# Cross-attention on eight cores: the combined value weight is made first, and the projections then follow as audio, text, text

**Trace summary.** The page is one execution under the profiler, slowest core; times in us unless marked ns, Lnnn a source line. Parts: engine busy times, 40 slices in busy tenths (PEclk is TensorE's granted clock), DMA queues, the critical chain, the costliest instruction groups (busy, mean ns, idle before and its releaser), DMA issues.

```text
span 132.7 us, 1653 instructions; the slowest of 8 cores (130.0 to 132.7 us)
## 1 busy us (share of the span) xinstructions
PE 118.8 (89%) x559; PEld 98.2 (74%) x559; DVE 92.0 (69%) x155; ACT 79.8 (60%) x160; POOL 57.3 (43%) x56
## 2 busy tenths in 40 slices
PE   7529999999999999998999999999999999999500
PEld 7427888888888787767888888888888888878400
DVE  0249858999999989995666742699944594225970
ACT  4045615998799799945239962492082963675700
POOL 2000000030878130389970333969459202966920
PEclk9965899999999999999999999999999999999965
DMA  4899999207978350000600000000002200021245
GB/s 114 100 377 360 263 306 350 109 0 206 352 182 297 79 242 0 0 0 0 233 4 0 0 5 0 0 0 2 0 5 79 79 0 0 0 112 46 79 103 134
DMA packets 5911, 14.00 MB, mean 105 GB/s; under 512 B 784, under 2 KB 1552, under 8 KB 5520
## 3 DMA queue, kind: packets, MB, share of 16 engines
q1 hardware_dynamic: 5760, 13.78, 33.6%
q10 hardware_dynamic: 144, 0.13, 0.4%
HBM read 11.81 MB, written 2.10 MB: 105 GB/s over the span
## 4 chain that ended last, share of the span: by engine, by line
PE 68%; DVE 15%; DMA 5%; issue 4%; ACT 3%; DVEq 1%; SPq 0%
PE bank L240 46%; PE bank L262 17%; DMA xT_in<-in_x_cols 5%; PE bank L330 3%; DVE kT_lo L702 2%; PE bank L295 2%; DVE cT_lo L652 2%; DVE qT_lo L702 2%; DVE q_raw L695 2%; DVE wv_lo L783 1%; ACT wv_hi L584 1%; DVE xT_in L772 1%; DVE q_squares L689 1%; DVE res_parts L829 1%; PE bank L303 1%
## 5 line engine op out<-in xcount | busy, mean ns | idle before, releaser
L930 POOL TENSOR_TENSOR q_squares<-q_squares 128x512 f32<-128x512 f32 x3 | 3.9, 1301 | 31.9 <-ACT q_squares L460 31.9
L479 ACT ACTIVATE probs<-bank,s_bias 128x512 f32<-128x512 f32 x8 | 5.5, 688 | 17.0 <-DVE s_bias L710 17.0
L240 PE MATMUL bank<-pT_hi,c_hi 128*128 128x512 f32 x36 | 14.4, 401 | 0.0
L240 PE MATMUL bank<-pT_hi,c_lo 128*128 128x512 f32 x36 | 14.1, 391 | 0.0
L240 PE MATMUL bank<-pT_lo,c_hi 128*128 128x512 f32 x36 | 14.0, 390 | 0.0
L240 PE MATMUL bank<-kT_hi,qT_hi 128*128 128x512 f32 x32 | 12.7, 396 | 0.0
L240 PE MATMUL bank<-kT_lo,qT_hi 128*128 128x512 f32 x32 | 12.5, 390 | 0.0
L240 PE MATMUL bank<-kT_hi,qT_lo 128*128 128x512 f32 x32 | 12.5, 390 | 0.0
L940 POOL TENSOR_TENSOR c_lo<-c_in,c_hi 128x384 fp32r<-128x384 f32 x8 | 10.0, 1287 | 1.3 <-ACT c_hi L443 1.3
L708 DVE TENSOR_REDUCE s_max<-bank 128x1 f32<-128x512 f32 x8 | 5.5, 686 | 5.9 <-PE bank L240 5.9
L930 POOL TENSOR_TENSOR k_squares<-k_squares 128x512 f32<-128x512 f32 x3 | 3.9, 1290 | 13.0 <-ACT k_squares L460 13.0
(11 more groups left out here) (146 smaller groups left out, 347.1 us busy)
## 6 DMA issues: line engine op xcount, KB each, us to landing
c_in<-in_ctx_rows SPq DMA_DIRECT2D x2, 768.0 KB, 6.7
q_raw<-in_w_text SPq DMA_DIRECT2D x4, 256.0 KB, 7.0
xT_in<-in_x_cols SPq DMA_DIRECT2D x4, 256.0 KB, 7.2
probs<-in_w_out SPq DMA_DIRECT2D x4, 256.0 KB, 10.8
xT_in<-in_x_cols SPq DMA_DIRECT2D x1, 1024.0 KB, 10.2
y<-in_x_rows SPq DMA_DIRECT2D x1, 1024.0 KB, 10.0
xT_in<-in_x_rows SPq DMA_DIRECT2D x1, 1024.0 KB, 5.0
out_rows<-y SPq DMA_DIRECT2D x4, 256.0 KB, 2.5
```

Source lines behind the costliest of these rows:

```text
L240: last = nc.tensor.matmul(psum, l, r, start=(k == 0 and n == 0), stop=(k == chunks - 1 and n == 2))
L479: nc.scalar.activation(probs[:, t, :], S[t][:, :], ACT.Exp, scale=SCALE, bias=s_bias[:, t:t + 1], accum_out=p_sum[:, t:t + 1]).then_inc(s_ ...
L930: nc.gpsimd.tensor_tensor(side.squares[:, 0, :], side.squares[:, 0, :], side.squares[:, c, :], ALU.add).then_inc(side.added, 1)
```

**Starting point.**

| what | value |
|---|---|
| time, median of 2 runs | 134.94 us (134.53 to 135.35) |
| the profiled execution's own time | 134.65 us |
| span of its slowest core (core 4) | 132.7 us, mean granted clock 0.952 |
| spans of the other cores | 130.0 to 131.5 us, clock 0.964 to 0.987 |
| TensorE busy on core 4 | 118.8 us (89%) |
| VectorE, ScalarE, GpSimd busy | 92.0, 79.8, 57.3 us |

**Computes.**

```python
text_p  = x @ W_text + b_text                 # x: 16 x 512 x 512
audio_p = ctx @ W_audio + b_audio             # ctx: 16 x 512 x 384
Q = layer_norm(text_p, g1, beta1);  K = layer_norm(audio_p, g2, beta2);  V = audio_p
alpha = softmax(Q @ K.T / sqrt(512))
out = layer_norm((alpha @ V) @ W_out + b_out + x, g_out, beta_out)      # all float32
```

**Modification.**

`wv` is made first, chunk by chunk, from its own pairs of loads (each chunk of `W_audio.T` and of `W_out` is one contiguous piece of HBM with a semaphore of its own). Then come audio of batch 0 into all of `R`, text of batch 0 into all of `S`, and text of batch 1 into `R`. The statistics of a side use a bank that depends on the batch. The row means of the audio weights and of `wv` move to ScalarE (an accumulating pass scaled by -1/512, made before the rounding pass). `W_out` stays in the buffer of `y0` and the residual parts are made later; the residual row's two products stand inside the first context product. Bias additions and square sums move between engines, mostly onto VectorE. The outputs of batch 1 are made tile by tile, and the warm-up has 9 products in place of 11.

```diff
-    WARM_UP = 11
+    WARM_UP = 9
...
-        wo_in, waT_in = probs, c_in
+        wo_in, waT_in = y0, c_in
...
-        TEXT0, AUDIO0 = (S[0], S[1], S[2], R[3]), (R[0], R[1], R[2], S[3])
...
+            for k in range(KH):
+                sp.dma_start(waT_in[:, k, :], w_audio_t[k * P:(k + 1) * P, :]).then_inc(s_waT_in[k], DMA)
+                sp.dma_start(wo_in[:, k, :], w_out[k * P:(k + 1) * P, :]).then_inc(s_wo_in[k], DMA)
+            for inp, src, w, w_src, landed, w_landed, chunks in (
+                    (cT_in, ctx_cols, wa_in, w_audio, s_cT0, s_wa, KD), (xT_in, x_cols, wt_in, w_text, s_xT0, s_wt, KH)):
...
+            for c in range(KH):
+                sp.wait_ge(s_xTlo, c + 1)
+                sp.dma_start(xT_in[:, c, :], x_cols[1, :, c * L:(c + 1) * L]).then_inc(s_xT1[c], DMA)
...
+            def residual_row():
+
+                pe.wait_ge(s_ones_r, 1)
+                pe.wait_ge(s_resphi, 1)
+                pe.wait_ge(audio.biased, 2 * KH)
+                nc.tensor.matmul(R[3][:, :], ones_r[:, :], res_parts_hi, start=True, stop=False)
+                pe.wait_ge(s_resplo, 1)
+                nc.tensor.matmul(R[3][:, :], ones_r[:, :], res_parts_lo, start=False, stop=True).then_inc(s_resmm, 1)
...
-            project_as_cut(text, s_xThi, s_xTlo, s_wthi, s_wtlo, lambda k: k == 2 and sum_biases())
-            pe.wait_ge(s_bmean, 1)
-            project_as_cut(audio, s_cThi, s_cTlo, s_wahi, s_walo)
-            pe.wait_ge(text.biased, KD)
-            wv_chunk(0)
+            wv_product()
+            project_as_cut(audio, s_cThi, s_cTlo, s_wahi, s_walo,
+                           between=lambda k, n: (k, n) == (1, 1) and sum_biases())
...
+            project_as_cut(text, s_xThi, s_xTlo, s_wthi, s_wtlo, wv_bank_evicted, audio_statistics)
+            pe.wait_ge(audio.biased, 1)
+            project1(text, 0, s_xTlo1, lo_last=True)
+            pe.wait_ge(audio.biased, 2)
+            project1(text, 1, s_xTlo1)
             sum_squares(text, 0)
...
+            pe.wait_ge(audio.biased, 3)
+            project1(text, 2, s_xTlo1, ks=range(2))
             spread(text, 0)
...
+            project1(text, 2, s_xTlo1, ks=range(2, KH))
+            pe.wait_ge(audio.normed, KH)
+            project1(text, 3, s_xTlo1)
+            for t in range(T):
+                scores(0, t)
...
-            first_outputs(1)
-            output(1, 2)
+            for t in range(T - 1):
+                output(1, t)
...
+            def first_audio_hi(c):
+
+                act.wait_ge(s_wa[c], DMA)
+                nc.scalar.activation(wa_hi[:, c, :], wa_in[:, c, :], ACT.Copy, scale=-1.0 / H,
+                                     accum_out=w_mean[:, c:c + 1]).then_inc(s_wamean, 1)
+                act.wait_ge(s_cT0[c], DMA)
+                cut(cT_hi[:, c, :], cT_in[:, c, :], s_cThi)
...
+            for k in range(KH):
+                wv_factor_lo(k)
+            for c in range(KD):
+                first_audio_lo(c)
...
+            text_mean(0)
+            text_mean(1)
+            for i in range(KD):
+                wv_rest(i)
+            text_mean(2)
+            text_mean(3)
```

More of the change, by code:

```diff
@@ L114, in cross_attention @@
         s_cT0 = [sem(f"cT_of_batch0_landed{c}") for c in range(KD)]
-        s_wv_in = [sem(f"wv_factors_landed{k}") for k in range(KH)]
-        s_xT1, s_cT1 = sem("xT_of_batch1_landed"), sem("cT_of_batch1_landed")
+        s_waT_in = [sem(f"waT_landed{k}") for k in range(KH)]
+        s_wo_in = [sem(f"wo_landed{k}") for k in range(KH)]
+        s_xT1 = [sem(f"xT_of_batch1_landed{c}") for c in range(KH)]
+        s_cT1 = sem("cT_of_batch1_landed")
         s_c_in = [sem(f"c_of_batch{b}_landed") for b in range(BATCHES)]
@@ L200, in _ @@
-            sp.wait_ge(s_xTlo, KH)
-            sp.dma_start(xT_in[:, :, :], x_cols[1, :, :].rearrange("p (c l) -> p c l", c=KH)).then_inc(s_xT1, DMA)
+                if inp is cT_in:
+                    sp.dma_start(cols[:, :, :], vectors.rearrange("p (v c) -> p v c", v=6)).then_inc(s_cols, DMA)
+            for row, v in ((res_row, b_out), (go_row, g_out), (be_row, beta_out)):
+                sp.dma_start(row[:, :], v.rearrange("(a h) -> a h", a=1).partition_broadcast(P)).then_inc(s_rows, DMA)
@@ L204, in _ @@
             sp.dma_start(y0[:, :, :], x_rows[0, :, :].rearrange("p (t h) -> p t h", t=T)).then_inc(s_x_in[0], DMA)
[L205 to L210, removed]
+            sp.wait_ge(s_xTlo1, KH)
@@ L246, in tile, with project_as_cut @@
                 return lambda k: three(left_hi[:, k, cols_t], left_lo[:, k, cols_t], right_hi[:, k, :], right_lo[:, k, :])
-            def project_as_cut(side, in_hi_made, in_lo_made, w_hi_made, w_lo_made, before_second_pass=lambda k: None):
+            def project_as_cut(side, in_hi_made, in_lo_made, w_hi_made, w_lo_made, bank_free=lambda c: None,
+                               between=lambda k, n: None):
                 for k in range(side.chunks):
@@ L257, in project_as_cut @@
                             pe.wait_ge(w_lo_made, k + 1)
-                        if n == 1:
-                            before_second_pass(k)
+                        between(k, n)
                         for c in range(KH):
+                            if k == 0 and n == 0:
+                                bank_free(c)
                             l, r = tile(c, side.w_hi, side.w_lo, side.in_hi, side.in_lo)(k)[n]
@@ L263, in project_as_cut @@
                                                     stop=(k == side.chunks - 1 and n == 2))
-                            if k == side.chunks - 1 and n == 2:
+                            if n == 2 and k == side.chunks - 1:
                                 last.then_inc(side.product_made, 1)
+                            elif n == 2 and c == KH - 1:
+                                last.then_inc(side.chunk_used, 1)
             def project1(side, c, in_lo_made, lo_last=False, ks=None):
-                in_lo = lambda k: pe.wait_ge(in_lo_made, done(1, side.chunks, k))
+                in_lo = lambda k: pe.wait_ge(in_lo_made, k + 1)
                 of = tile(c, side.w_hi, side.w_lo, side.in_hi, side.in_lo)
@@ L294, in sum_squares @@
                 for t in range(T):
-                    last = nc.tensor.matmul(side.stat[:, t:t + 1], side.squares[:, 0, t * P:(t + 1) * P], ones[:, 0:1],
+                    last = nc.tensor.matmul(side.stats[b][:, t:t + 1], side.squares[:, 0, t * P:(t + 1) * P], ones[:, 0:1],
                                             start=True, stop=True)
@@ L302, in spread, with wv_product @@
                 for t in range(T):
-                    last = nc.tensor.transpose(side.stat[:, t * P:(t + 1) * P],
+                    last = nc.tensor.transpose(side.stats[b][:, t * P:(t + 1) * P],
                                                side.rstd[:, t:t + 1].broadcast_to([P, P]), ident[:, :])
                 last.then_inc(side.spread, 1)
[L307 to L311, removed]
+            def wv_product():
+                for k in range(KH):
+                    for n in range(3):
+                        if n == 0:
+                            pe.wait_ge(s_waThi, k + 1)
+                            pe.wait_ge(s_wohi, k + 1)
+                        elif n == 1:
+                            pe.wait_ge(s_wolo, k + 1)
+                        else:
+                            pe.wait_ge(s_waTlo, k + 1)
+                        for i in range(KD):
+                            l, r = tile(i, waT_hi, waT_lo, wo_hi, wo_lo)(k)[n]
+                            last = nc.tensor.matmul(S[i][:, :], l, r, start=(k == 0 and n == 0),
+                                                    stop=(k == KH - 1 and n == 2))
+                            if k == KH - 1 and n == 2:
+                                last.then_inc(s_wvmm, 1)
             def scores(b, t):
@@ L316, in chunk @@
                     pe.wait_ge(text.lo_made, done(b, KH, k))
-                if b == 0 and t < KD:
-                    pe.wait_ge(s_wvlo, t + 1)
-                elif b == 1 and t < KD:
+                if b == 1 and t < KD:
                     pe.wait_ge(s_pclo, done(0, KD, t))
-                else:
-                    pe.wait_ge(audio.normed, done(b, KH, KH - 1))
+                elif t == KD:
+                    pe.wait_ge((text, audio)[b].normed, done(b, KH, KH - 1))
                 passes(S[t][:, :], KH, s_smm, tile(t, qT_hi, qT_lo, kT_hi, kT_lo), range(KH),
@@ new lines, in wv_bank_evicted, with audio_statistics @@
+            def wv_bank_evicted(c):
+                if c < KD:
+                    pe.wait_ge(s_wvlo, c + 1)
+                else:
+                    pe.wait_ge(s_bmean, 1)
+            def audio_statistics(k, n):
+                if (k, n) == (2, 0):
+                    sum_squares(audio, 0)
+                elif (k, n) == (3, 0):
+                    pe.wait_ge(s_ident, 1)
+                    spread(audio, 0)
```

(251 more changed lines are left out.)

118 lines of the change are left out of this document (39 added, 79 removed).

**Effect.** Run time went up by 4.4%.

The changed kernel took 140.79 us (median of 11 runs), the kernel before 134.64 us on the same chip (10 runs): the ratio is 1.0435, 95% interval 1.0388 to 1.0482. It is slower by some 6 us, outside the forecast range and on the other side of it.

What follows compares the result with a forecast made beforehand. TensorE was taken to bound the kernel; gains of 0.4 us (start), 0.7 (squares), 0.2 (tail) and some 0.2 (smaller pauses) made 1.5 us, giving 133.4 us, range 131.6 to 135.2.

Steps and rivals of the forecast that it cites:

- the change can only remove TensorE's losses: Whole kernel: TensorE bounds it and the number of large products stays, so only losses can go; 1.5 us gained in all.
- the strongest way to the other side: VectorE's long fixed order makes TensorE wait 2 us at text's start, 1 us before square sums: about 136.5 us; no own chance.
- VectorE gets more work between the score tiles but has room there: Between score tiles: VectorE takes on bias additions and residual parts and has room for them; no cost was put on it.
- The earlier start: First product on TensorE: first chunk pair 448 KB, not 512, and rounding that waits for no row mean gain 0.4 us.
- the half clock was to remain: After the late start: on a late core the pause stays as long, so half clock, some 2.5 us, is neither won nor lost.
- The warm-up: Before the first product: two of eleven warm-up products go, so it ends some 0.8 us sooner, with nothing won or lost.
- The wait of 0.7 us for the squares: Ahead of the text row sums: text of batch 1 is projected two stages ahead, so this wait goes; 0.7 us gained.
- The tail: End of kernel: finishing tile 0 no longer precedes the last tile's left half, 0.4 us, less 0.2 us for less hidden rounding.

**Why the prediction was wrong.**

The forecast was 133.4 us, a small gain, and the kernel took 140.79 us where the one before took 134.64. The main cause is that TensorE waits in two places for small results that VectorE makes late: once because VectorE's fixed order puts them behind a late load (4.47 us, and half clock after it), and once because GpSimd's additions slow VectorE just ahead of TensorE's need (2.1 us). With both put right the kernel took 135.2 us in two executions, beside a median of 134.9 us for the kernel before.

- **The main step that failed: it was taken that the change can only remove TensorE's losses.** Since the number of products stays, a new loss had to come from a wait, and none was put into the sum. At the start of text TensorE's first product into the fourth bank waited 4.47 us on the slowest core for the bias means, whose input had been ready for some 9 us and lay in that bank, because VectorE stood in front of them waiting for the last text weight chunk, landed at 28.0 us. TensorE's clock then fell to 1.2 GHz, after 4.5 us in which it had done nothing: four products started over 1.84 us (30.74 to 32.58) where the pace at 2.4 GHz is 0.91. With the means of the last two chunks taken later on VectorE, and nothing else changed, the ratio to the kernel before fell from 1.0435 to 1.0285, and on the slowest core the stop was gone and the clock stayed full.
- **A wait of this kind had been named as the strongest way to the other side, at 2 us and 136.5 us in all.** VectorE was indeed held by the last text weights; what failed was the size, and that it was kept out of the sum. The time this way gave was still within 2% of the kernel before, and over 2% slower had a chance of 6%. The stop at text was 5.4 us (4.47 for the bias means, 0.95 for the first remainders), not 2; the 1 us that this way put before the square sums came as 0.76 us. In the new order the text chunks come last of all first loads, and three broadcast loads stand right behind them. With these broadcasts moved later the slowest chunk landed 8.4 to 11.4 us after issue on the eight cores, not 9.5 to 15.4, and the ratio was 1.0290. The fall of the clock after such a stop was left out of the price: 12 products from 30.74 to 35.48 took 4.7 us where 2.7 is the pace, 2.0 us more.
- **The step that VectorE gets more work between the score tiles but has room there failed at one place.** The residual row is now made inside the first context product, so GpSimd adds the residual of both batches from 87.5 to 98.4 us, and the second half of that (from 92.5 on) runs just while VectorE makes the audio remainders of batch 1. Three of the four took about 1.8 us each, the fourth, with GpSimd done, 0.74, and the first score tile took 4.8 us of TensorE, not 2.7. With GpSimd's second half of these additions held back until the remainders were made, the four took 2.73 us together, not 5.87, the stretch that follows shrank from 33.7 to 31.6 us on all eight cores, and the ratio was 1.0211. A count of free time on VectorE did not show this. The trace of the kernel before held a sign of it: there the same four took 4.63 us, beside other work of GpSimd, but VectorE began them 3.5 us ahead of TensorE's first score and not 1.9.
- **The earlier start was right in kind and far too small.** It was priced at 0.4 us, from a smaller first pair of loads and a rounding that waits for no row mean, and the half clock was to remain. TensorE's first product came at 5.23 us, not 9.10, on the slowest cores, and between 4.9 and 5.7 us on all eight, where they had been spread from 6.6 to 9.1. The warm-up ended 0.4 us sooner, not 0.8 as taken; the pause before the first product was 0.48 us, not 3.96, and the clock stayed at 1.0 behind it, which is another 2.5 us on the slowest core. The old wait on that core was for the piece of the activations, landed at 7.7 us; the row mean had been ready since 4.1 us and cost nothing. The new first pair is two contiguous pieces of weights; which of its properties makes it land early was not tested. On the slowest core none of this arrives at the end: whatever comes before, the fourth bank of text can't start until the bias means are made at 28.9 us.
- **The wait of 0.7 us for the squares went as forecast, and another of the same size came.** The squares of the text of batch 1 are now ready in time. But TensorE waits 0.76 us for those of batch 0, which had no wait before: VectorE now makes all three additions of these squares, not two, and ends them only at 50.6 us, and TensorE comes to them 24 products behind its last product of that text, not 45.
- **The tail was won by more than forecast, 0.5 us and not 0.2, and by another way.** It shrank from 10.4 to 10.0 us behind the last tile's first product. The finishing of tile 0 still stands right ahead of the last tile's left half, since VectorE's order there is unchanged; it took 0.74 us, not 0.98. The rest of the difference was not traced.

The sum closes on the slowest cores: the last tile starts 7.1 us later (129.34 against 122.26); 4.4 us of it are there at the first scores of batch 0, in spite of the start won, 2.4 us come behind the first scores of batch 1, and 0.3 us between. The tail gives back 0.5 us. What keeps the kernel with the later means and the held-back additions together from a gain, in spite of the start won, was not taken apart by a run; its trace shows four waits of 0.6 to 1.1 us for remainders and squares made by VectorE, 3.3 us together.

**What to carry to other kernels.**

When an order of stages is turned round, follow every in-order engine and ask for each of its instructions what else it stands behind: a wait for a late load blocks the small result behind it, however long that has been ready. Put a load's first consumer as late in an engine's order as its own use allows, queue nothing that is not urgent behind the last load that is, and do not leave a small result in a PSUM bank that TensorE needs next. Where VectorE works against a deadline, read GpSimd's rows of the same stretch too.

**What the runs showed of the hardware that was not expected.**

- An operation of VectorE with both large inputs in SBUF was slowed by GpSimd's additions beside it: 1.76 to 1.83 us against 0.74. One in the same stretch whose second input was a PSUM bank was not (0.74 us at 93.03). GpSimd's own additions took up to 1.73 us, not 1.28. The Trainium skill, "SBUF — State Buffer", section "Who interferes with whom", says that an instruction of VectorE with two SBUF inputs contends with one of GpSimd that reads SBUF; the trace agrees. The Trainium skill, same page, section "SBUF: two separate sides", says that the one that starts first holds what they share for its whole instruction and the other blocks. Here the two went on in turn at about 1.7 us a pair (remainders starting at 93.69, 95.45 and 97.13), less than 0.74 + 1.28 = 2.02, so the measurement shows an overlap of some 0.3 us.
- A load that was issued first can be slowed by loads issued after it: with three broadcasts behind the text chunks the slowest of these took 14.0 to 15.4 us to land in four profiles, without them 11.4 in one.
- Short waits can be followed by half clock too. On core 3 of the changed kernel TensorE waited 0.78 us for the bias means and, one product later, 1.24 us for the remainders; the granted clock was 0.50 from 27 to 30 us.
- The time from issue to landing of the same load, the last text weight chunk, differed between cores of one execution by a factor of 1.6 (9.5 us on core 0, 15.4 on core 5). A wait that core 0 did not have at all cost core 5 4.5 us and the clock, and the slowest core makes the time.
